# Moving roundings, remainders, a bias and a value copy within the job loops of ScalarE and VectorE

**Profile.** One profiled execution on the slowest core, in us unless ns is written; L12 is line 12 of the kernel. 1 busy time (PEld: TensorE's weight loads), 2 busy tenths in 40 slices (PEclk: granted clock), 3 DMA queues, 4 the chain that ended last, 5 costly groups with the idle time before them and its releaser, 6 DMA issues.

```text
span 157.2 us, 3631 instructions; the slowest of 8 cores (156.5 to 157.2 us)
## 1 busy us (share of the span) xinstructions
PE 148.6 (94%) x1248; PEld 137.2 (87%) x1248; DVE 103.6 (66%) x327; ACT 104.8 (67%) x289; POOL 80.3 (51%) x85
## 2 busy tenths in 40 slices
PE   6989999999999999999999999999999999699980
PEld 5579999999999989999998999999998998476750
DVE  0187878877758777475669677877733018999953
ACT  3146977795695968525674978677428758999930
POOL 4056465371652838956349375990006999800001
PEclk9999999999999999999999999999999999999999
DMA  5999999999886779981995435099300000000000
GB/s 161 195 290 309 321 334 312 297 330 316 257 207 212 239 187 232 300 261 24 190 284 153 129 96 144 30 215 252 140 4 0 0 0 2 2 4 0 4 0 33
DMA packets 8946, 25.42 MB, mean 162 GB/s; under 512 B 1120, under 2 KB 1376, under 8 KB 8672
## 3 DMA queue, kind: packets, MB, share of 16 engines
q1 hardware_dynamic: 8928, 25.19, 56.4%
HBM read 25.05 MB, written 0.13 MB: 160 GB/s over the span
## 4 chain that ended last, share of the span: by engine, by line
PE 75%; ACT 10%; DVE 5%; DMA 4%; issue 3%; POOL 1%; POOLq 0%; SPq 0%; ACTq 0%; DVEq 0%
PE Ob L1092 9%; PE Qb L1055 8%; ACT wqo_ring L710 5%; PE Kb L997 4%; PE PTb L1078 4%; PE Kb L998 4%; PE Kb L999 4%; PE Vb L997 4%; PE Vb L999 4%; PE Vb L998 4%; DMA first<-first_dram 4%; PE Sb L997 3%; PE Wb L997 2%; PE Sb L999 2%; PE Sb L998 2%
## 5 line engine op out<-in xcount | busy, mean ns | idle before, releaser
L415 POOL TENSOR_TENSOR wkvl<-wkv_ring,wkvh 128x1024 fp32r<-128x1024 f32 (+1 forms) x15 | 32.6, 2172 | 37.0 <-ACT wkvh L567 33.2
L604 ACT ACTIVATE prob<-Sb,nmax 128x257 f32<-128x257 f32 x32 | 14.9, 472 | 13.4 <-DVE nmax L750 13.4
L546 ACT ACTIVATE keys_hi<-Kb 128x512 fp32r<-128x512 f32 x16 | 9.7, 606 | 15.3 <-PE Kb L999 11.6
L997 PE MATMUL Vb<-wkvh,cTl 128*128 128x256 f32 x60 | 17.9, 299 | 0.0
L997 PE MATMUL Kb<-cTh,wkvl 128*128 128x256 f32 x60 | 17.4, 290 | 0.0
L1092 PE MATMUL Ob<-PT,values 128*128 128x128 f32 x124 | 16.8, 278 | 0.4 <-ACT PT L612 0.3
L1055 PE MATMUL Qb<-hT,wqo_ring 128*128 128x128 f32 x128 | 16.9, 275 | 0.0
L998 PE MATMUL Kb<-cTl,wkvh 128*128 128x256 f32 x60 | 16.8, 281 | 0.0
L999 PE MATMUL Kb<-cTh,wkvh 128*128 128x256 f32 x60 | 16.8, 281 | 0.0
L998 PE MATMUL Vb<-wkvl,cTh 128*128 128x256 f32 x60 | 16.8, 280 | 0.0
L999 PE MATMUL Vb<-wkvh,cTh 128*128 128x256 f32 x60 | 16.8, 280 | 0.0
(11 more groups left out here) (203 smaller groups left out, 443.6 us busy)
## 6 DMA issues: line engine op xcount, KB each, us to landing
wkv_ring<-wkv_dram SPq DMA_DIRECT2D x12, 768.0 KB, 7.1
wqo_ring<-wq_dram SPq DMA_DIRECT2D x16, 256.0 KB, 7.2
wqo_ring<-wo_dram SPq DMA_DIRECT2D x16, 256.0 KB, 6.7
wkv_ring<-w_dram SPq DMA_DIRECT2D x2, 1024.0 KB, 10.0
wkv_ring<-wkv_dram SPq DMA_DIRECT2D x7, 256.0 KB, 8.0
wkv_ring<-wkv_dram SPq DMA_DIRECT2D x2, 512.0 KB, 8.3
rows<-rows_dram SPq DMA_DIRECT2D x1, 704.0 KB, 9.8
gw<-gw_dram SPq DMA_DIRECT2D x1, 640.0 KB, 8.4
```

Of the source, the lines that this page charges most:

```text
L415: pool.tensor_tensor(wkvl[i][:, part], wkv[J % RAW_KV][:, part], wkvh[i][:, part].bitcast(F32), ALU.subtract).then_inc(wkv_lo, 1)
L604: act.activation(prob[:, h, :], Sb[h][:, 0:T1], ACT.Exp, bias=nmax[:, h:h + 1], accum_out=sums[:, h:h + 1]).then_inc(exp_done, 1)
L997: pe.matmul(out, w_lo, m_hi, start=first, stop=False)
```

**Timings so far.**

| what | value |
|---|---|
| three runs | 158.79, 158.79 and 174.3 us; median 158.79 us |
| profiled execution | span 157.2 us on the slowest core (156.5 to 157.2 us over the cores); the page gives no other time of it |
| TensorE matmuls | 148.6 us, 94% |
| VectorE | 103.6 us, 66% |
| ScalarE | 104.8 us, 67% |
| GpSimd | 80.3 us, 51% |
| granted TensorE clock | 1.00 of full speed in every stretch of core 5 |

**Reference program.**

```python
def _cross_attention(q_in, kv_in, wq, bq, wk, bk, wv, bv, wo, bo, bias_k, bias_v):
    qh = (q_in @ wq + bq).reshape(b, q_len, H, K)
    kh = (kv_in @ wk + bk).reshape(b, t, H, K)
    vh = (kv_in @ wv + bv).reshape(b, t, H, K)
    kh = jnp.concatenate([kh, bias_k], axis=1)   # broadcast over b
    vh = jnp.concatenate([vh, bias_v], axis=1)
    logits = jnp.einsum('bqhk,bthk->bhqt', qh, kh) / scale
    weights = jax.nn.softmax(logits, axis=-1)
    ctx = jnp.einsum('bhqt,bthk->bqhk', weights, vh).reshape(b, q_len, H * K)
    return ctx @ wo + bo

x = res + _cross_attention(_layer_norm(x), ctx, ...)    # layer 1: groups 0 to 7
x = res + _cross_attention(_layer_norm(x), ctx, ...)    # layer 2: groups 8 to 15
x = x + gelu(_layer_norm(x) @ w_fc1 + b_fc1) @ w_fc2 + b_fc2
# then the grouped attention: k = ctx @ Wk + bk, v = ctx @ Wv + bv, ...
```

**Change tried.** Four operations are moved, and none is added or dropped. ScalarE rounds the weights of job 9 behind the exponentials of group 7, and no longer in group 6 ahead of the copy of the turned probabilities. VectorE makes the key remainder of job 8 behind group 7's row maxima (it was the last operation of group 6); the remainder of group 8's output weights and the grouped bias behind group 9's row maxima (they were the last of group 8); and the values of job 14 behind group 15's row maxima (they were the last of group 14). Here `NG` is 8 and `LAST` is 15; `early_splits(6)` is job 9, and `early_splits(7)` is job 10.

```diff
--- before.py
+++ after.py
@@ -637,6 +637,8 @@
             for G in range(GROUPS):
                 mid, before, late, turning, last = key_value_jobs(G)
                 exps(G)
+                if G == NG - 1:
+                    weights_hi(NG + 1)
                 if G % NG < NG - 1:
                     query_hi(G + 1)
                 if G % NG:
@@ -653,7 +655,7 @@
                     turned_out(G)
                     output_weights_hi(G)
                     value_weights_hi(3)
-                if G < NG:
+                if G < NG and G != NG - 2:
                     for J in early_splits(G):
                         weights_hi(J)
                 if G:
@@ -840,11 +842,25 @@
             query_lo(0)
             value_out(0)
             key_lo(1)
+
+            def grouped_bias():
+                dve.wait_ge(gkv_done, 1)
+                dve.wait_ge(rows_in, 16)
+                row = rows[:, R_BKV:NROWS].rearrange("p (o c) -> p o c", o=1).to_broadcast([P, TC, KVW])
+                dve.tensor_tensor(kvn[:, :, :], Vb[:, :, 0:KVW], row, ALU.add).then_inc(kvn_ready, 1)
+
             for G in range(GROUPS):
                 mid, before, late, turning, last = key_value_jobs(G)
                 row_max(G)
                 if G == 0:
                     key_weights_lo(2)
+                if G == NG - 1:
+                    key_lo(NG)
+                if G == NG + 1:
+                    output_weights_lo(NG)
+                    grouped_bias()
+                if G == LAST:
+                    value_out(LAST - 1)
                 normalize(G)
                 if G % NG < NG - 1:
                     query_lo(G + 1)
@@ -854,20 +870,15 @@
                 for kind, J in mid:
                     if kind == early:
                         (key_lo if kind == "K" else value_out)(J)
-                if 0 < G < LAST:
+                if 0 < G < LAST and G != NG:
                     output_weights_lo(G)
                 if G == 0:
                     key_weights_lo(3)
                 for kind, J in mid:
-                    if kind == after:
+                    if kind == after and G not in (NG - 2, LAST - 1):
                         (key_lo if kind == "K" else value_out)(J)
                 if G == 0:
                     output_weights_lo(G)
-                if G == NG:
-                    dve.wait_ge(gkv_done, 1)
-                    dve.wait_ge(rows_in, 16)
-                    row = rows[:, R_BKV:NROWS].rearrange("p (o c) -> p o c", o=1).to_broadcast([P, TC, KVW])
-                    dve.tensor_tensor(kvn[:, :, :], Vb[:, :, 0:KVW], row, ALU.add).then_inc(kvn_ready, 1)
                 if G % NG == NG - 1:
                     n = G // NG + 1
                     if G < LAST:
```

**Outcome.** Run time went up by 1.3%.

The changed kernel takes 1.0126 times as long as the kernel before, 95% interval 1.0097 to 1.0156. Its runs were 160.5, 160.94 and 160.95 us against 158.35 to 158.79 us, about 2 us more. (Other executions of both kernels, at 174 to 178 us, had a lower granted clock on one die and are left out.) The forecast was 159.7 us in a range of 158.4 to 160.5 us: the direction was right, the size half of what came.

What follows compares the result with a forecast made beforehand. TensorE was taken to set the pace, with GpSimd's delayed queue starting the second layer later. The terms +1.55 - 0.35 - 0.2 gave +1.0 us, forecast as 159.7 us, range 158.4 to 160.5 us.

Steps and rivals of the forecast that it cites:

- TensorE sets the pace; what counts is when a moved operation ends.: Where the change acts, TensorE's matmuls follow at about 0.12 us; a moved operation matters only if ending later than TensorE needs.
- The rounding starts when the exponentials leave off, GpSimd's split 2.3 us later than before, its gap of 0.76 us closes, and the power and job 11's keys come 1.55 us later.: Turn between layers: job 9's split moves from 58.17 to about 60.5; GpSimd's delay starts the second layer about 1.5 us later.
- split and value row take about 3.05 us: GpSimd, job 9: both operations together take about 3.05 us, so job 10's split starts at about 63.55, 1.55 us later.
- What TensorE gains by the earlier copy of job 6's turned probabilities is swallowed by the wait for the layer norm.: Job 6's turned probabilities: TensorE gains 0.4 us, but the later second-layer start swallows it, so the sum counts none.
- The other way: the layer norm has slack, and GpSimd's delay is absorbed.: Strongest opposing case: TensorE keeps its job 7 gain, three removed waits (0.4 + 0.35 + 0.2) give about 157.9 us; no separate chance.
- Job 9 gives 0.35 us back.: Job 9: row maximum about 0.55 us sooner; of the weight load's 0.58 us wait some 0.35 are won.
- the forecast wait for the grouped bias: Job 9: the grouped bias, now later, holds up the value job before the weight load a little; no separate size.
- At job 15 the wait of 0.19 us goes, 0.2 us won.: Job 15: the wait of 0.19 us disappears, entered as 0.2 us saved in the sum.
- The sum.: Whole kernel: +1.55 - 0.35 - 0.2 = +1.0 us, predicted 159.7 us; chance of within 2% 0.96.

**Why the prediction had the right direction and half the size.**

The changed kernel is about 2 us slower (ratio 1.0126, interval 1.0097 to 1.0156), 1.0 us was forecast, and the middle one of its runs, 160.94 us, lies above the range's end of 160.5 us. **The main cause is the move of ScalarE's rounding of job 9's weights behind job 7's exponentials: alone it makes the kernel 1.0139 times as long (1.012 to 1.0158), and on core 4 it starts the second layer 2.13 us later.** GpSimd can't begin that job's split (the remainder of its key and value weights). From there its queue of splits and value rows (a bias row behind each split) runs without a gap into the power of the layer norm between the layers. With one of these splits (job 11's) cut from 1,024 to 128 columns, which leaves part of the computation out, the power came back to within 0.10 us of its old place and the changed kernel fell from 1.0126 to 1.0033. Two terms of the forecast's sum failed: job 9's split and value row were priced too low, and at job 15 a gain was booked where there was a loss. Times "from the mark" below are counted on one core from the row maxima of job 6, which the change doesn't reach.

- *TensorE sets the pace; what counts is when a moved operation ends.* Right: its busy time hardly moved (148.6 and 148.1 us), and the loss is all waits.
- *The rounding starts when the exponentials leave off, GpSimd's split 2.3 us later than before, its gap of 0.76 us closes, and the power and job 11's keys come 1.55 us later.* The order of the chain was right, its size was not: the power and job 11's keys came 2.04 us later on core 4. Right was the later start of job 9's split, 60.05 - 50.80 = 9.25 us from job 6's row maxima on core 4 against 57.73 - 50.84 = 6.89, so +2.36. The term mis-sized is "split and value row take about 3.05 us": it took 3.47 us (60.05 to 63.52), as the value row took 1.19 us and not 0.74. VectorE's remainder of job 7's output weights, which before ran in GpSimd's gap (60.71 to 61.39, between a value row ending at 60.79 and a split starting at 61.55, on core 4), now fell on the split: it took 1.93 us, ending at 62.98, 0.55 us after the split, and GpSimd's value row, begun at 62.38, ended 0.59 us after that. Each seems to have waited for the other. The trace of the kernel before has the same pattern in the first layer on every core: on core 4 a VectorE remainder of weights, begun at 18.00 beside a split that ended at 18.54, took 1.08 us and ended 0.54 us after it, and the value row, begun at 18.50, took 1.18 us and ended 0.60 us after that. So the price could have been read before the change. The Trainium skill, page "SBUF — State Buffer", section "Who interferes with whom", says that a VectorE instruction with two inputs in SBUF contends with a GpSimd instruction that reads SBUF, and that the contention is an exclusive lock. The durations here agree: VectorE's remainder ended 0.55 us after the split and not before it, and the value row took 1.19 us. The collision came with this move alone too (1.93 and 1.19 us), and stayed away in the kernel with only job 14's values moved (0.69 and 0.74 us). It was not undone by itself in a run; that it is worth about 0.45 us is read from the durations.
- *What TensorE gains by the earlier copy of job 6's turned probabilities is swallowed by the wait for the layer norm.* The gain was lost, but earlier than that: already the sums of job 7 began 0.52 us later than before (11.69 against 11.17 us from the mark), as ScalarE came late with job 6's output rounding and job 7's turned probabilities. With job 11's split cut short the row maxima of job 8 were still 0.37 us late, with the power 0.10 us late; that is about what would show of that lateness without GpSimd.
- *The other way: the layer norm has slack, and GpSimd's delay is absorbed.* It was not. TensorE stood still 1.08 us before it turned the normalized rows, where it had no wait before, and 0.53 us ahead of job 11's keys, where it was 0.24.
- *Job 9 gives 0.35 us back.* Right, a little more: 0.47 us between the row maxima of jobs 8 and 10, with the forecast wait for the grouped bias at 0.19 us. Alone, the move of job 8's output-weight remainder and the grouped bias gave 0.41 us by the trace; their time, 0.9984 (0.9959 to 1.0009), doesn't tell that from nothing.
- *At job 15 the wait of 0.19 us goes, 0.2 us won.* Wrong, in sign too, and the larger miss: that wait did go, but 0.65 us were lost there. The prediction looked at what stood in front of the row maxima and not at who reads the values that were moved. TensorE's sums of job 14 need them and stand in its program ahead of the last value job; they waited 0.96 us. With this move alone the kernel took 1.0038 times as long (1.0025 to 1.005).
- *The sum.* From the traces of core 4 it is 2.04 - 0.47 + 0.65 = 2.22 us, the forecast was 1.55 - 0.35 - 0.2 = 1.0 us (on 158.79 us this is 159.8, not the 159.7 that was said). Of the 1.22 us between them 0.85 are job 15, 0.49 the turn, and -0.12 job 9. The three parts that were run alone (job 9's weights; job 8's output-weight remainder with the grouped bias; job 14's values) add up to 2.12 - 0.41 + 0.66 = 2.37 us at the MLP's normalized rows by their traces. The remaining one, job 8's key remainder behind job 7's row maxima, was not run alone; in the changed kernel these maxima start 0.09 us sooner (6.41 us from the mark in place of 6.50), and what the move is worth in time stays open.

**What to carry to other kernels.**

For each operation that is put later, list every reader of its result in program order, and compare the new end with the first of them, not only with the operation that now goes ahead: job 14's values were moved past their reader. A rounding that feeds a long queue on another engine is as urgent as the end of that queue, even if its own first reader is microseconds away. When an order of VectorE and GpSimd is shifted, look too at which of their operations now run at the same time, and search the trace of the kernel before for a pair that already does: its longer durations are the price.

**What the runs showed of the hardware.**

GpSimd and VectorE stopped each other inside instructions here, and no wait was shown for it, only a longer duration. With the power ahead of job 11's split, VectorE's two row operations (128x128, from SBUF to SBUF) took 3.09 us while GpSimd's 2.39 us split ran, and 0.60 us when the split was made to wait for them; moving the power ahead in the queue gave nothing there, as the queue's wait came back as a stretched instruction (1.0146 with the power first, against 1.0126). With job 9's split running on GpSimd when it began, VectorE's 128x512 subtraction of two SBUF tensors took 1.93 us and not 0.68, and GpSimd's value row behind that split 1.19 us and not 0.74. A subtraction with one input in PSUM kept its time beside such a split: in the run with the split behind the rows, job 10's key remainder began at 69.78, with the split running from 69.31 to 71.68, and took 0.69 us.
